# A two-layer graph network: the order and the buffers of the second layer's edge loop

### Which function is being tuned?

```python
def _L1_gnn_ref(x, edge_attr, edge_index, W_edge, W_n2m, Wq, bq, Wk, bk, Wv, bv, We, ...):
    src, dst = edge_index
    ee = edge_attr @ W_edge.T
    m = x @ W_n2m.T
    q, k, v = ((m @ W.T + b).reshape(n, HEADS, OUTC) for W, b in ((Wq, bq), (Wk, bk), (Wv, bv)))
    e = (ee @ We.T).reshape(-1, HEADS, OUTC)
    alpha = jnp.einsum('ehc,ehc->eh', q[dst], k[src] + e) * scale
    amax = jax.ops.segment_max(alpha, dst, num_segments=n)
    expa = jnp.exp(alpha - amax[dst])
    asum = jax.ops.segment_sum(expa, dst, num_segments=n)
    alpha = expa / (asum[dst] + 1e-16)
    msg = (v[src] + e) * alpha[..., None]
    out = jax.ops.segment_sum(msg, dst, num_segments=n)
    ...
x = x + _L0_gnn_ref(_layernorm(x), src, dst, edge_attr_256, ...)
x = x + _L0_ffn_ref(_layernorm(x)[None], ...)[0]
x = x + _L1_gnn_ref(_layernorm(x), edge_attr_64, edge_index, ...)
x = x + _L1_ffn_ref(_layernorm(x)[None], ...)[0]
```

### What does the change do?

The second layer's loop is written out turn by turn. Keys and values have three buffers, freed in three parts, and POOL reads the indices where they are. DVE scores turn t+1 and then sums turn t, carrying the queries of turn t+2 between the sums. The copies of the transposed groups of turn t+2 stand between ACT's scalings of turn t. ACT also maps the segment marks and stores the maxima. The sync engine loads edges four turns and queries two turns ahead. In the first stage and in the routing only POOL's loop changes. The second layer is shown by its new lines, since the old ones stand in the kernel above.

```diff
         @block.gpsimd
         def _(pool):
-            with pool.Fori(0, turns) as i:
-                for h in range(2):
-                    gate(pool, done[h], i + 1, passed)
-                    pool.tensor_copy(ix[h][:], g.src[:, bass.ds((i * 2 + h) * BC, BC)]).then_inc(ixd, 1)
-                    gate(pool, ixd, i * 2 + h + 1, passed)
-                    for k in range(BC):
-                        pool.indirect_dma_start(zg[h][:, k, :], None, ztable,
-                                                bass.IndirectOffsetOnAxis(ap=ix[h][:, k:k + 1], axis=0)).then_inc(z_got[h], 16)
+            for t in range(2 * turns):
+                h = t % 2
+                pool.wait_ge(done[h], t // 2 + 1)
+                for k in range(BC):
+                    col = t * BC + k
+                    pool.indirect_dma_start(zg[h][:, k, :], None, ztable,
+                                            bass.IndirectOffsetOnAxis(ap=g.src[:, col:col + 1], axis=0)).then_inc(z_got[h], 16)
...
+    KV = 3
+    cut = (0, 6, 12, BC)
+    PARTS = len(cut) - 1
+    kv = [s.sb(f"kv{k}", [P, BC, KW]) for k in range(KV)]
...
+            def load_edges(t):
+                if t >= 2:
+                    sp.wait_ge(ea_used, t - 1)
+                sp.dma_start(ea[t % 2][:], rows[:, cols(t), :]).then_inc(ea_got[t % 2], 16)
+            def load_queries(t):
+                if t >= 2:
+                    sp.wait_ge(q_used, t - 1)
+                sp.dma_start(qd[t % 2][:], qrows[:, cols(t), :]).then_inc(q_got[t % 2], 16)
+            for t in range(2):
+                load_edges(t)
+            for t in range(2):
+                load_queries(t)
+            for t in range(2, 4):
+                load_edges(t)
+            for t in range(T):
+                if t + 4 < T:
+                    load_edges(t + 4)
+                if t + 2 < T:
+                    load_queries(t + 2)
+                sp.wait_ge(done, t + 1)
+                sp.wait_ge(peaked, t + 1)
+                sp.dma_start(out[:, cols(t), :], ob[t % 2][:]).then_inc(stored[t % 2], 16)
             for h in range(2):
...
+                sp.wait_ge(stored[h], 16 * (T // 2))
         @block.gpsimd
         def _(pool):
...
+            for t in range(T):
+                for n in range(PARTS):
+                    if t >= KV:
+                        pool.wait_ge(freed, (t - KV) * PARTS + n + 1)
+                    for k in range(cut[n], cut[n + 1]):
+                        col = t * BC + k
+                        pool.indirect_dma_start(kv[t % KV][:, k, 0:2 * MSG], None, kvtable,
+                                                bass.IndirectOffsetOnAxis(ap=g.src[:, col:col + 1], axis=0)).then_inc(got[t % KV], 16)
+            for k in range(KV):
+                pool.wait_ge(got[k], 16 * BC * ((T - k + KV - 1) // KV))
         @block.tensor
         def _(pe):
...
+            def turn(n):
+                t, gi = divmod(n, NG)
+                if gi == 0:
+                    pe.wait_ge(ea_got[t % 2], 16 * (t // 2 + 1))
+                if n >= 2:
+                    pe.wait_ge(copied, n - 1)
+                for z, k in enumerate(groups[gi]):
+                    ins = pe.transpose(pt[n % 2][0:RAD, z * P:(z + 1) * P], ea[t % 2][:, k, :], g.ident[:])
+                ins.then_inc(turned, 1)
+                if gi == NG - 1:
+                    pe.wait_ge(turned, n + 1)
+                    pe.sem_inc(ea_used, 1)
+            def embed(n):
+                gi = n % NG
+                pe.wait_ge(copied, n + 1)
+                if n >= NG:
+                    pe.wait_ge(e_read, n - NG + 1)
+                for z, k in enumerate(groups[gi]):
+                    ins = pe.matmul(pe_[gi][:, z * P:(z + 1) * P], eat[n % 2][:, z * P:(z + 1) * P], wedge[:],
+                                    start=True, stop=True)
+                ins.then_inc(e_ready, 1)
+            turn(0)
+            for n in range(T * NG):
+                if n + 1 < T * NG:
+                    turn(n + 1)
+                embed(n)
         @block.scalar
         def _(act):
...
+            def copy(n):
+                wide = len(groups[n % NG]) * P
+                act.wait_ge(turned, n + 1)
+                if n >= 2:
+                    act.wait_ge(e_ready, n - 1)
+                act.activation(eat[n % 2][:, 0:wide], pt[n % 2][0:RAD, 0:wide], ACT.Copy).then_inc(copied, 1)
+            def map_segments(t):
+                if t >= 2:
+                    act.wait_ge(scored, t - 1)
+                cs = reset[:, cols(t)].rearrange("p (o c) -> p o c", o=1)
+                act.activation(fresh[t % 2][:, :, 1:], cs.to_broadcast([P, HEADS, BC]), ACT.Copy).then_inc(mapped, 1)
+                act.activation(until[t % 2][:, :, 1:BC], cs[:, :, 1:].to_broadcast([P, HEADS, BC - 1]),
+                               ACT.Copy).then_inc(mapped, 1)
+            def weigh(t):
+                act.wait_ge(scored, t + 1)
+                act.activation(wd[t % 2][:, :, 0:1], wd[t % 2][:, :, 0:1], ACT.Exp)
+                act.activation(kv[t % KV][:, :, 2 * MSG:].rearrange("p c h -> p h c"), wd[t % 2][:, :, 1:],
+                               ACT.Exp).then_inc(weighed, 1)
+            def keep_maxima(t):
+                if t >= 2:
+                    act.wait_ge(stored[t % 2], 16 * (t // 2))
+                act.activation(ob[t % 2][:, :, S:].rearrange("p c h -> p h c"), mb[t % 2][:, :, 1:],
+                               ACT.Copy).then_inc(peaked, 1)
+            def scale(t, copies):
+                act.wait_ge(weighed, t + 1)
+                act.wait_ge(got[t % KV], 16 * BC * (t // KV + 1))
+                act.wait_ge(e_read, (t + 1) * NG)
                 for k in range(BC):
                     for a in range(VH, HEADS):
...
+                        vv = kv[t % KV][:, k, MSG + a * OUTC:MSG + (a + 1) * OUTC]
+                        ins = act.activation(vv, vv, ACT.Copy, scale=kv[t % KV][:, k, 2 * MSG + a:2 * MSG + a + 1])
+                    ins.then_inc(scaled, 1)
+                    if copies and k % 3 == 0:
+                        copy(copies.pop(0))
+                for n in copies:
+                    copy(n)
+            act.wait_ge(cleared, 1)
+            for t in range(2):
+                map_segments(t)
+            for gi in range(2 * NG):
+                copy(gi)
+            for t in range(T):
+                weigh(t)
+                keep_maxima(t)
+                if t + 2 < T:
+                    map_segments(t + 2)
+                scale(t, [(t + 2) * NG + gi for gi in range(NG)] if t + 2 < T else [])
         @block.vector
         def _(v):
             ln = Links(v, dve)
...
+            def carry_query(t, k):
+                before = qd[t % 2][:, k - 1, :] if k else qd[1 - t % 2][:, BC - 1, :]
+                col = t * BC + k
+                return v.scalar_tensor_tensor(out=qd[t % 2][:, k, :], in0=before, scalar=keep[:, col:col + 1],
+                                              in1=qd[t % 2][:, k, :], op0=ALU.mult, op1=ALU.add)
+            def score(t):
+                h = t % 2
+                keys = kv[t % KV][:, :, 0:MSG]
+                v.wait_ge(got[t % KV], 16 * BC * (t // KV + 1))
+                for gi, cs in enumerate(groups):
+                    part = kv[t % KV][:, cs[0]:cs[0] + len(cs), 0:2 * MSG].rearrange("p c (z m) -> p c z m", z=2)
+                    e = pe_[gi][:, 0:len(cs) * P].rearrange("p (c o m) -> p c o m", o=1, m=P).to_broadcast([P, len(cs), 2, P])
+                    v.wait_ge(e_ready, t * NG + gi + 1)
                     v.tensor_tensor(part, part, e, ALU.add).then_inc(e_read, 1)
...
+                v.wait_ge(e_read, (t + 1) * NG)
+                ln.settle()
+                ln.link(v.tensor_tensor(keys, qd[h][:], keys, ALU.mult))
                 ln.mark(v.tensor_reduce(sc[:, :, 1:].rearrange("p h c -> p c h"),
...
+                                        keys.rearrange("p c (h d) -> p c h d", h=HEADS), AX.X, ALU.add))
                 ln.link(v.tensor_copy(sc[:, :, 0:1], mb[1 - h][:, :, BC:B1]))
...
+                v.wait_ge(mapped, 2 * (t + 1))
+                if t >= 2:
+                    v.wait_ge(peaked, t - 1)
+                ln.link(v.tensor_tensor_scan(flat(mb[h], HB), flat(fresh[h], HB), flat(sc, HB), 0.0, ALU.add, ALU.max))
+                ln.link(v.tensor_tensor_scan(flat(top, HB)[:, ::-1], flat(until[h], HB)[:, ::-1], flat(mb[h], HB)[:, ::-1], 0.0,
                                              ALU.add, ALU.max))
...
+                if t >= 2:
+                    v.wait_ge(weighed, t - 1)
+                    v.wait_ge(done, t - 1)
                 ln.mark(v.tensor_tensor(wd[h][:, :, 1:], sc[:, :, 1:], top[:, :, 1:], ALU.subtract))
...
+                v.scalar_tensor_tensor(out=wd[h][:, :, 0:1], in0=mb[h][:, :, 0:1], scalar=reset[:, t * BC:t * BC + 1],
+                                       in1=top[:, :, 1:2], op0=ALU.add, op1=ALU.subtract).then_inc(scored, 1)
+            def sum_up(t):
```

(165 more changed lines are left out.)

14 lines of the change are left out of this document (1 added, 13 removed).

### Where does the old version spend its time?

One profiled execution on the slowest core, in us unless ns is written; L12 is line 12 of the kernel. 1 busy time (PEld: TensorE's weight loads), 2 busy tenths in 40 slices (PEclk: granted clock), 3 DMA queues, 4 the chain that ended last, 5 costly groups with the idle time before them and its releaser, 6 DMA issues. The chain is left out here.

```text
span 5644.8 us, 51557 instructions
## 1 busy us (share of the span) xinstructions
PE 2188.8 (39%) x8512; PEld 1622.2 (29%) x8512; DVE 3263.2 (58%) x9684; ACT 1565.5 (28%) x4608; POOL 3004.3 (53%) x3137
## 2 busy tenths in 40 slices
PE   0400000002318987445455452310566656566400
PEld 0300000001216763333333331110445544445300
DVE  4467677776893236888888886784322222222217
ACT  1133333332003321555555552102122212122100
POOL 3477777775000005666666664103477777777750
PEclk9855555556659998555555555655578877778755
DMA  2478887784008004555555552001311211111115
GB/s 78 99 266 299 300 293 290 291 301 156 22 8 367 0 12 138 196 192 195 191 194 198 187 196 73 16 0 37 59 36 40 42 35 38 40 38 40 35 49 194
DMA packets 248172, 739.70 MB, mean 131 GB/s; under 512 B 85474, under 2 KB 140556, under 8 KB 218412
## 3 DMA queue, kind: packets, MB, share of 16 engines
q1 hardware_dynamic: 111596, 487.98, 23.5%
q0 software_dynamic: 121760, 237.55, 15.8%
q10 hardware_dynamic: 14752, 13.51, 0.8%
HBM read 459.94 MB, written 278.91 MB: 131 GB/s over the span
## 5 line engine op out<-in xcount | busy, mean ns | idle before, releaser
L1958 POOL DMA_INDIRECT x1l_ge<-rtable,x1l_ix x1024 | 976.5, 954 | 328.4 <-issue 302.0
L1571 POOL DMA_INDIRECT g1e_kv<-kvtable,g1e_ix x782 | 819.0, 1047 | 261.4 <-issue 224.2
L952 POOL DMA_INDIRECT g0e_zg<-ztable,g0e_ix x782 | 769.1, 983 | 262.7 <-issue 225.8
L1593 PE MATMUL g1e_pe<-g_wedge,g1e_eat 64*128 64x128 f32 x1564 | 417.1, 441 | 588.0 <-ACT g1e_eat L1610 582.7
L1593 PEld LDWEIGHTS g1e_pe<-g_wedge,g1e_eat 64*128 64x128 f32 x1564 | 349.5, 323 | 685.0 <-ACT g1e_eat L1610 679.2
L1624 ACT ACTIVATE g1e_kv<-g1e_kv 128x32 f32<-128x32 f32 x2346 | 501.7, 307 | 4.9
L761 PE MATMUL car_pr<-car_diag,g_ones 128*128 128x128 f32 x24 | 9.5, 501 | 1227.0 <-DVE car_diag L716 1227.0
L2099 PE MATMUL x1l_ph<-x1l_xt,x1r_w 128*128 128x320 f32 x1280 | 383.9, 460 | 248.3 <-ACT x1l_ht L2143 247.7
L999 DVE SCALAR_TENSOR_TENSOR g0e_ob<-g0e_ob,g0e_wd,g0e_zg 128x256 f32<-128x256 f32 x782 | 380.8, 487 | 71.3 <-ACT g0e_zg L1022 12.7
L2109 PE MATMUL x1l_py<-x1r_w,x1l_ht 128*128 128x256 f32 x1600 | 366.2, 390 | 25.4 <-DVE x1l_yb L2015 25.4
L618 POOL DMA_INDIRECT qfirst<-g1p_q,qs_ai x50 | 49.1, 982 | 602.8 <-DVE qkv_out L1782 601.6
(11 more groups left out here) (439 smaller groups left out, 5084.7 us busy)
## 6 DMA issues: line engine op xcount, KB each, us to landing
gat_sums<-g0e_ob SPq DMA_DIRECT2D x46, 2193.0 KB, 8.3
g0e_ea<-in_edge_attr SPq DMA_DIRECT2D x46, 2176.0 KB, 13.9
msg_sums<-g1e_ob SPq DMA_DIRECT2D x46, 1156.0 KB, 4.2
qfirst<-f_zero SPq DMA_DIRECT2D x46, 1088.0 KB, 27.0
g1e_qd<-qfirst SPq DMA_DIRECT2D x46, 1088.0 KB
expert_outputs<-x1l_yb SPq DMA_DIRECT2D x40, 640.0 KB, 3.0
x1g_y<-expert_outputs SPq DMA_DIRECT2D x10, 2560.0 KB
g1e_ea<-in_edge_attr SPq DMA_DIRECT2D x46, 544.0 KB
```

The lines of the kernel that those rows point to most:

```text
L952: pool.indirect_dma_start(zg[h][:, k, :], None, ztable, bass.IndirectOffsetOnAxis(ap=ix[h][:, k:k + 1], axis=0)).then_inc(z_got[h], 16)
L1571: pool.indirect_dma_start(kv[h][:, k, 0:2 * MSG], None, kvtable, bass.IndirectOffsetOnAxis(ap=ix[h][:, k:k + 1], axis=0)).then_inc(got[h], 16)
L1593: ins = pe.matmul(pe_[gi][:, z * P:(z + 1) * P], eat[n % 2][:, z * P:(z + 1) * P], wedge[:], start=True, stop=True)
L1958: pool.indirect_dma_start(ge[k][:, c, :], None, table, bass.IndirectOffsetOnAxis(ap=ix[k][:, c:c + 1], axis=0)).then_inc(got[k], 16)
```

### What were the times without the change?

| what | value |
| --- | --- |
| time, median of 3 (lowest to highest) | 5650.01 us (5648.71 to 5650.07) |
| profiled execution: its own time, its span | 5646.48 us, 5644.8 us |
| second layer's edge stage | 2226 to 3454 us of the span |
| busy in these 1228 us: DVE, POOL, ACT, PE | 1055.1, 827.8, 665.5, 616.6 us |
| granted TensorE clock in it | 0.50 (1.2 GHz) |
| first add of the scores, two turns in a row | 2798.80 and 2825.50 us |
| DVE idle in the stage for PE's products | 93.1 us in 90 waits |
| gathers of the three edge stages (x count, mean, idle before them for issue) | x782 983 ns 225.8 us; x782 1047 ns 224.2 us; x1024 954 ns 302.0 us |
| whole span: DVE, POOL, PE, ACT busy | 58%, 53%, 39%, 28% |

### What happened to the run time?

| what | before | after |
| --- | --- | --- |
| median of 11 runs (lowest to highest), us | 5648.71 (5646.19 to 5653.57) | 5661.33 (5658.27 to 5663.65) |
| span of the profiled execution, us | 5644.8 | 5659.4 |
| second layer's edges, first gather to last sum, us | 2226.2 to 3453.0 | 2214.3 to 3489.1 |
| one turn of them in mid-stage (first add to first add), us | 26.2 on average | 27.5 (27.2 on average with the first and last turns) |
| first stage, first to last gather, us | 1040.1 | 1024.8 |

What follows compares the result with a forecast made beforehand. The second layer's turn was bound by the late query load: 11.4 + 7.4 + 11.8 = 30.6 us, stage +184 us; the other gather stages give 57 back, net +127, so 5775 us, range 5660 to 5860.

Steps and rivals of the forecast that it cites:

- the direction: Whole kernel: predicted slower, net +127 us; chances slower 0.77, same 0.03, faster 0.2.
- The new wait: Second layer's store queue: query load of turn t+2 issues only behind edge load of t+4, which waits for t+2's transposes.
- The landing: Second layer, edges and queries, 1632 KB: estimated 7 us to land plus 0.4 for issue.
- The point where the edge buffer comes free: Second layer: last transposes, behind three groups of products, end about 11.4 us after scoring of t+1 begins.
- The sums: Second layer, DVE: sums and turnaround take 11.8 us of a turn, after waiting at their start for the queries.
- the 184 us forecast for the stage: Second layer's edge stage: 44 turns of 30.6 us and 42 us around them, 1388 us instead of 1204.
- the 57 us of the forecast: First stage and routing, paced by POOL: dropping the index copy and the wait behind it gives about 57 us back.
- The range: Whole kernel: 5660 to 5860 us, said to cover 29 to 33 us a turn.
- What DVE was to save: Second layer, per turn: waits for PE 2.0 us, for ACT 0.5, three small copies 0.6; alone leaving 22.9 of 26.2.
- The way the time could have ended on the other side: Second layer: queries land before DVE finishes scoring; turns 23 us, stage some 139 us earlier, about 5455 us; faster, chance 0.2.

### Why the forecast had the direction right and the size wrong

**The main cause of the measured outcome.** The rewritten loop of the second layer makes DVE wait 6.4 us in each of its 42 steady turns (268.6 us in all) for queries whose load stands in the queue behind an edge load that cannot go yet. This eats everything that the rest of the rewrite gains, and 48 us more. With the order of those two loads exchanged (and, once before the loop, the first release of the queries set behind the first scores) the kernel takes 5513.4 us instead of 5661.3, and the wait is gone. The exchange brings about 150 us and not 268.6, because then POOL's gathers set the pace, at 24.0 us a turn, and DVE waits 137.3 us for them.

**The new wait, point by point.** The wait and its path were forecast right; what failed are two terms of the price of a turn, the time until the edge buffer is free and above all the time of the sums. The prediction said that the queries of turn t+2 are issued only once turn t+2 is transposed, and that the sums of turn t wait for them. The trace shows just that chain. It priced a turn at 11.4 us (from the first add of the scores until the transposes have freed the edge buffer) + 7.4 us (issue and landing of the queries) + 11.8 us (sums) = 30.6 us; measured were 9.9 + 7.6 + 10.0 = 27.5 us.
- The landing (7.4 forecast, 7.6 measured) was right. It came from transfers of 512 KB and 2048 KB in the page of before.
- The point where the edge buffer comes free was put 1.5 us too late. A group of products (2.07 us) and a group of transposes (1.06 us) were added with the gaps between them, to about 3.4 us. On the chip products begin 2.99 us after those of the group before (2814.94 and 2817.93 us): the end of the transposes in the timeline lies over the start of the next products. And the last group of a turn is a single column, whose transposes take 0.42 us and not 1.06.
- The sums were put 1.8 us too long, and this is the step that failed most. The prediction took the 12.3 us from the start of the sums to the next scores in the timeline of before, less 0.5 for waits, as DVE's own time. It was ACT's: its 51 scalings of a turn took 10.90 us, which is 0.64 us for the three of a column, and DVE, which alone would take 0.53, waited for each. Two runs show it: with DVE's 17 query carries left out of every turn the kernel before took 5645.9 us, ratio 1.0000 (0.9991 to 1.0010); with one of ACT's three scalings left out as well it took 5558.4 us, ratio 0.9843. After the change ACT works on a turn while DVE scores the next one, so it is ahead, and a column takes 0.53 us (sums at 2837.00 and 2837.53 us).

ACT's scalings of one turn in the kernel before, and two of DVE's sums 0.64 us apart with a carry between them (timeline):

```profile
2813.23 10.90 ACT L1624 ACTIVATE g1e_kv<-g1e_kv 128x32 f32<-128x32 f32 x51
...
2822.33 0.36 DVE L1711 SCALAR_TENSOR_TENSOR g1e_ob<-g1e_ob,g1e_kc,g1e_kv 128x132 f32<-128x132 f32 x1
2822.60 0.34 DVE L1658 SCALAR_TENSOR_TENSOR g1e_qd<-g1e_qd,g1e_kc 128x128 f32<-128x128 f32 x1
2822.97 0.36 DVE L1711 SCALAR_TENSOR_TENSOR g1e_ob<-g1e_ob,g1e_kc,g1e_kv 128x132 f32<-128x132 f32 x1
```

44 turns at 3.1 us less are 136 us, the whole distance between the 184 us forecast for the stage and the 48 us measured.

**How much of the direction was luck.** The stage's 48 us more stand against what the two other gather stages gave back. Had these given the 57 us of the forecast, and not 38, the kernel would have come out 6 to 9 us faster than before. So the direction held by only 12.6 us, and it held because the other two stages gave back 19 us less than forecast, which had nothing to do with the reason given for it. The range is no support either: the prediction said that it covers 29 to 33 us a turn, but by its own sum those are 5705 to 5880 us, and the stated 5660 to 5860 are 28.0 to 32.5 us a turn. The measured turn of 27.5 us lies below both, and the measured 5661.3 us stands at the range's very edge.

**What DVE was to save.** The prediction took off 2.0 us a turn for DVE's waits for PE, 0.5 for those for ACT and 0.6 for copies and wrote 22.9 us; 26.2 less these is 23.1. The list of DVE's waits for ACT (17.7 and 4.2 us in the whole stage) hid the pacing. A sum waits for ACT's result and also for the carry beside it; that wait was covered by the carry's own time and carried no name. With the carries left out it shows, as 0.28 us a column (185.5 us in 669 waits). The prediction's saving for ACT, 0.5 us a turn, should have been about 2.3 us. That makes 21.3 us a turn for DVE alone, and with the loads exchanged the turns without a wait took 21.1 us.

**The gather stages.** Forecast were 57 us back from the two loops without index copies. The two loops alone gave 38 us (5611.3 us; ratio 0.9933, 0.9915 to 0.9951). In the changed kernel the routing paid 22.7 us of about 24, as forecast. The first stage paid 15.3 us of about 33, since there POOL ran into its next limit at once: 21.9 us of waits for DVE to free a buffer, which were 0.3 us before.

**The way the time could have ended on the other side.** The prediction named queries that land before DVE has finished scoring, with turns of 23 us and 5455 us. The kernel with the loads exchanged is this case. It came to 24.0 us a turn (1078.6 us from the first turn's product of queries and keys to the last turn's, over 45) and 5513.4 us. That the wait goes when the queries land in time was right. The pace was POOL's alone, though, while DVE needed 21.1 us. POOL's gathers took 1.10 us each in that kernel against 1.05 before, which is 1.0 us a turn and 44 us of the 58 us between; the first stage's smaller gain is another 18 us, together slightly more than the 58.

### What carries over to other kernels?

When loads of several streams share one in-order queue, a load waits for every wait in front of it: put the load with the early release and the early use first, and check each against the point where it is needed, not only against its own buffer. A chain on one engine that alternates with another engine's results has the pace of the slower; compare the two engines' time per element before calling a stretch one engine's own. And a stretch that gets denser on DVE can slow the gathers that POOL issues beside it, so look at the longest gather after such a change. That more row buffers keep the gain is likely but not shown, since no run here changed their number alone.

### What did the runs show of the hardware?

**A row of short DVE operations can hold a POOL gather for as long as it lasts.** A gather takes 0.95 us on POOL. Beside sums and carries that follow each other without a pause (0.53 us a column) in the kernel before with one of ACT's three scalings left out, one gather in 22 of the 46 turns took 6.8 to 7.4 us. In the changed kernel, whose row is as dense, the longest was 2.62 us. With the carries out as well, DVE's sums left small gaps (0.48 us from one start to the next, 0.35 us each), and the gathers beside them took 0.95 us. With sums and carries at 0.63 us a column, as in the kernel before, they took 0.95 us too. The Trainium skill (GPSIMD Engine Reference, Specifications) says that GpSimd shares its SBUF interfaces with VectorE, with contention for "DVE instructions in a 2-port perf mode or with two SBUF inputs"; both the sum and the carry read two tensors from SBUF, and the long gathers agree with it, though most gathers beside the dense row took only 1.02 us. In the kernel before, the product L1673, also of two SBUF tensors, lengthens one gather a turn, here from 0.95 to 2.39 us (timeline), while the adds L1671, which read one input from PSUM, do not:

```profile
2804.34 1.22 DVE L1671 TENSOR_TENSOR g1e_kv<-g1e_kv,g1e_pe 128x1024 f32<-128x1024 f32 x1 [2.07 <-PE g1e_pe L1593]
2804.65 0.95 POOL L1571 DMA_INDIRECT g1e_kv<-kvtable,g1e_ix  x1 [0.30 <-issue]
...
2806.30 2.43 DVE L1673 TENSOR_TENSOR g1e_kv<-g1e_qd,g1e_kv 128x2176 f32<-128x2176 f32 x1
...
2807.16 2.39 POOL L1571 DMA_INDIRECT g1e_kv<-kvtable,g1e_ix  x1 [0.30 <-issue]
```

Why some gathers beside a dense row take 1.02 us, others 2.6 and others 7.4 is open; no run here tells them apart.

**Leaving work out made a kernel slower.** With one of ACT's three scalings left out and nothing else changed, the kernel before went from 5652.6 to 5711.5 us, and its faster sums held POOL's gathers, for which DVE then waited 257.5 us instead of 7.6. With the carries left out too the long gathers were gone, and the time was 5558.4 us.
